# First batch ahead of the others in an attention and expert kernel, zero fills over two periods, and the rows of the maximum sent by ScalarE

**Profiler page.** The page is one execution under the profiler, slowest core; times in us unless marked ns, Lnnn a source line. Parts: engine busy times, 40 slices in busy tenths (PEclk is TensorE's granted clock), DMA queues, the critical chain, the costliest instruction groups (busy, mean ns, idle before and its releaser), DMA issues.

```text
span 754.6 us, 9956 instructions
## 1 busy us (share of the span) xinstructions
PE 521.3 (69%) x2442; PEld 300.5 (40%) x2442; DVE 304.7 (40%) x846; ACT 172.4 (23%) x396; POOL 330.8 (44%) x518
## 2 busy tenths in 40 slices
PE   0348408578786874796859878878788877777850
PEld 0223204334343432343324645545555544454530
DVE  7305105375647464557344133333332332323324
ACT  0010004243323242333411222222211211121210
POOL 0234201034838372766876400000317577847574
PEclk9999999776556555655559999999999999999995
DMA  5045982442533343221121587787889889979892
GB/s 194 2 83 123 385 235 58 56 119 47 113 89 92 102 102 92 79 78 64 58 110 48 174 252 245 244 262 238 269 265 275 275 269 281 280 251 283 265 282 71
DMA packets 74220, 128.42 MB, mean 170 GB/s; under 512 B 10505, under 2 KB 43530, under 8 KB 72786
## 3 DMA queue, kind: packets, MB, share of 16 engines
q1 hardware_dynamic: 62722, 92.97, 43.9%
q0 software_dynamic: 11184, 34.88, 13.2%
q10 hardware_dynamic: 288, 0.26, 0.1%
HBM read 86.42 MB, written 41.45 MB: 169 GB/s over the span
## 4 chain that ended last, share of the span: by engine, by line
DMA 34%; PE 20%; SPq 17%; DVE 11%; issue 9%; POOL 6%; ACT 2%; POOLq 0%; DVEq 0%
DMA XR<-tok_rows 17%; DMA YG<-mt 8%; PE pav L984 4%; DVE mx L705 4%; PE pt L1129 3%; DMA YG<-mrows_d 3%; SPq L326 3%; SPq L325 3%; PE ps L949 3%; DMA parts_d<-parts 3%; PE pt L970 3%; POOL tok_rows L445 2%; SPq L333 2%; SPq L338 2%; SPq L291 2%
## 5 line engine op out<-in xcount | busy, mean ns | idle before, releaser
L705 DVE TENSOR_REDUCE mx<-ps 128x2 f32<-128x512 f32 x128 | 85.8, 687 | 110.6 <-PE ps L949 108.7
L1114 PE MATMUL ps<-W,XT 128*128 128x352 f32 x356 | 122.2, 466 | 0.3 <-ACT XT L603 0.3
L567 ACT ACTIVATE PT<-pt 128x512 f32<-128x512 f32 x128 | 75.1, 596 | 145.9 <-PE pt L970 145.1
L970 PE MATMUL pt<-YG 79*128 79x256 bf16 x256 | 73.0, 393 | 48.7 <-DMA YG<-mt 47.7
L949 PE MATMUL ps<-YG 76*128 76x256 bf16 x256 | 73.8, 395 | 27.9 <-DVE mx L705 25.0
L1129 PE MATMUL pt<-W,INTT 88*128 88x256 f32 x352 | 91.2, 381 | 0.0
L884 DVE COPY YR<-pt 128x256 f32<-128x256 f32 x88 | 37.4, 425 | 120.9 <-PE pt L1129 120.9
L1107 PE MATMUL pj<-cs,XR 128*128 128x128 f32 x180 | 39.6, 303 | 63.3 <-DMA XR<-tok_rows 62.9
L508 POOL TENSOR_TENSOR poolpad<-powc 128x1 f32<-128x1 f32 x32 | 5.9, 198 | 163.2 <-DMA tok_rows<-YR 163.0
L445 POOL DMA_INDIRECT tok_rows<-h,idx x64 | 63.8, 997 | 18.4 <-issue 16.1
L511 POOL DMA_INDIRECT YG<-tok_rows,idxall x64 | 61.6, 963 | 19.3 <-issue 17.1
(11 more groups left out here) (176 smaller groups left out, 627.5 us busy)
## 6 DMA issues: line engine op xcount, KB each, us to landing
W<-wexp_dram SPq DMA_DIRECT2D x92, 352.0 KB, 3.4
W<-wdown_dram SPq DMA_DIRECT2D x92, 192.0 KB, 4.2
tok_rows<-zeros POOLq DMA_DIRECT2D x33, 512.0 KB, 10.5
XR<-tok_rows SPq DMA_DIRECT2D x92, 128.0 KB, 3.9
tok_rows<-YR SPq DMA_DIRECT2D x88, 128.0 KB, 3.7
YG<-parts_d SPq DMA_DIRECT2D x72, 64.0 KB
YG<-parts_d SPq DMA_DIRECT2D x24, 192.0 KB
parts_d<-parts SPq DMA_DIRECT2D x8, 384.0 KB, 2.8
```

What stands on the lines that cost most here:

```text
L567: nc.scalar.activation(PT[:, hp % QUAD, s, :, :], pt[:, n % 2, :].rearrange("p (h t) -> p h t", h=2), ACT.Exp).then_inc(S["probs_ready"], 1)
L705: v.tensor_reduce(mx[:, tt, 2 * u:2 * u + 2], ps[:, n % 2, :].rearrange("p (h s) -> p h s", h=2), AX.X, ALU.max).then_inc(S["s_used"], 1)
L970: last = mm(pt[:, n % 2, a * T:(a + 1) * T], Kst[:, b % AHEAD, head, s * P:(s + 1) * P], Qst[:, b % AHEAD, head, :], start=True, stop=True)
L1114: last = mm(ps[:, n % 2, 0:2 * I], XT[:, n % 2, k, :], W[:, n % NBUF, k * 2 * I:(k + 1) * 2 * I], start=(k == 0), stop=(k == KF - 1))
```

**Old kernel.**

| what | value |
|---|---|
| time, median of 3 runs | 757.08 us (756.99 to 760.37) |
| the profiled execution: its own time / its span | 756.91 us / 754.6 us |
| busy share: TensorE matmul, VectorE, ScalarE, GpSimd | 69%, 40%, 23%, 44% |
| first transposed scores of batch 0 (the chain) | 115.93 us |
| three transfers of `mt`, issue to landing, lowest / median / highest | 1.8 / 4.7 / 11.6 us |
| granted TensorE clock, 81 to 116 us / 218 to 256.6 us | 1.00 / 0.59 |
| TensorE and GpSimd busy in 218 to 256.6 us | 29.98 and 23.39 of 38.60 us |
| DMA share and rate, 81 to 116 us | 0.87, 290 GB/s |
| 19 zero fills of 512 KB each, issued by GpSimd | 70.09 to 80.37 us |

**Computes.**

```python
def layernorm(x):                              # over the last axis, eps 1e-5
    return (x - mean(x)) / sqrt(var(x) + 1e-5)

def attention(target, source, mask):           # 16 heads of 8; x is (8, 128, 256) = batch, channel, position
    q = Wq @ target + bq; k = Wk @ source + bk; v = Wv @ source + bv     # 128 x 128 weights
    dot = einsum('bhdt,bhds->bhts', q, k) / sqrt(8)
    m = mask[:, :, :, None] * mask[:, :, None, :]
    dot = m * dot - (1 - m) * 1e6
    return einsum('bhts,bhds->bhdt', softmax(dot, -1) * m, v)

def ffn(h):                                    # 1024 rows of 256; 64 experts, inner size 176, top 8
    s = sigmoid(h @ gate_w.T); c = s + e_bias
    # of 8 groups of 8 experts the 4 with the largest sum of their two best stay; of those the top 8 experts
    w = s[top8] / (sum(s[top8]) + 1e-20) * 2.5
    y = sum over the 8 of w * ((silu(h @ Wg.T) * (h @ Wu.T)) @ Wd.T)
    return y + (silu(h @ Sg.T) * (h @ Su.T)) @ Sd.T                      # shared expert, inner size 352

x = x + tanh(g_xattn) * attention(layernorm(x), ctx, mask)
x = x + tanh(g_ffn) * ffn(layernorm(x))
```

**Change tried.** The loads of x, the context and the mask are divided into batch 0 (first on SyncE's queue) and the seven others; VectorE takes batch 0's statistics alone and clears one of four value buffers before it goes on, and does the rest of its setting up after it has subtracted the first part of batch 0. GpSimd writes the constant rows of `Kst` (before: VectorE), takes the row scale of batch 0, and then that of the others. The 19 zero fills that GpSimd issued after the first stack, and the two of period 1, become 10 in period 0 and 11 in period 1. The three transfers of `mt` are issued by ScalarE behind its copy to `mt`, not by SyncE behind the stacks. In a period, `take_slots` of VectorE comes before `normalise_out`, and the first two scores of TensorE before `out_tokens`.

```diff
--- before.py
+++ after.py
@@ -39,6 +39,7 @@
 ROUNDS = TILES // NBUF
 FILL_ROWS = C * TOP // P
 FILL_FIRST = 16 * ((E + NBUF + FILL_ROWS) // NBUF)
+FILL_HALF = 10 * NBUF
 FILL_SIGNAL = 16 * (FILL_ROWS // NBUF)
 WG = KF * 2 * I
 WN = WG + 2 * T
...
@@ -256,14 +257,17 @@
 
         @block.sync
         def _(sp):
-            for dst, s in ((cs[:, :], cst), (ws[:, :], wsm), (bias[:, :, :], bv),
+            for dst, s in ((xall[:, 0, :], x[0, :, :]), (x1all[:, 0, :], ctx_in[0, :, :]),
+                           (ysh[:, 0, :], mask[0:1, :].broadcast_to([P, T]))):
+                sp.dma_start(dst, s).then_inc(S["first_in"], 16)
+            for dst, s in ((ws[:, :], wsm), (bias[:, :, :], bv), (cs[:, :], cst),
                            (ebb[:, :], eb.broadcast_to([P, E])),
                            (gates[:, 0:1], gx.broadcast_to([P, 1])), (gates[:, 1:2], gf.broadcast_to([P, 1]))):
                 sp.dma_start(dst, s).then_inc(S["const_in"], 16)
-            sp.dma_start(ysh[:, :, :].rearrange("p b t -> p (b t)"),
-                         mask.rearrange("b t -> (b t)").unsqueeze(0).broadcast_to([P, B * T])).then_inc(S["mask_in"], 16)
-            sp.dma_start(xall[:, :, :], x.rearrange("b c t -> c b t")).then_inc(S["x_in"], 16)
-            sp.dma_start(x1all[:, :, :], ctx_in.rearrange("b c t -> c b t")).then_inc(S["src_in"], 16)
+            sp.dma_start(ysh[:, 1:B, :].rearrange("p b t -> p (b t)"),
+                         mask[1:B, :].rearrange("b t -> (b t)").unsqueeze(0).broadcast_to([P, (B - 1) * T])).then_inc(S["mask_in"], 16)
+            sp.dma_start(xall[:, 1:B, :], x[1:B, :, :].rearrange("b c t -> c b t")).then_inc(S["x_in"], 16)
+            sp.dma_start(x1all[:, 1:B, :], ctx_in[1:B, :, :].rearrange("b c t -> c b t")).then_inc(S["src_in"], 16)
 
             def stack(b):
 
@@ -295,14 +299,6 @@
                     sp.dma_start(dst[QK_ROWS:ROWS, par, :, :], rows.unsqueeze(1).broadcast_to([MASK_ROWS, HEADS, T]))\
                       .then_inc(S["stacked"], 16)
 
-            def stack_max(b):
-
-                sp.wait_ge(S["mt_ready"], b + 1)
-                sp.nop(nofuse=True)
-                for i in range(PARTS):
-                    row = Qst[ROWS + i:ROWS + i + 1, b % AHEAD, :, :]
-                    sp.dma_start(row, mt[i * HEADS:(i + 1) * HEADS, :]).then_inc(S["max_stacked"], 16)
-
             sp.wait_ge(S["mrows_ready"], 1)
             sp.nop(nofuse=True)
             sp.dma_start(mrows_d, mrows[:, :]).then_inc(S["mrows_out"], 16)
@@ -310,13 +306,10 @@
             sp.nop(nofuse=True)
             for b in range(AHEAD - 1):
                 stack(b)
-            stack_max(0)
             sp.dma_start(shw[:, :], wshared).then_inc(S["shw_in"], 16)
             for b in range(B):
                 if b + AHEAD - 1 < B:
                     stack(b + AHEAD - 1)
-                if b + 1 < B:
-                    stack_max(b + 1)
 
             sp.wait_ge(S["etab_ready"], 1)
             tiles_used = sp.value_load(used[0:1, 0:1], min_val=LEAST_TILES, max_val=TILES)
@@ -357,17 +350,19 @@
 
         @block.gpsimd
         def _(pool):
-            nc.gpsimd.memset(zeros[:, :], 0.0).then_inc(S["pool_ready"], 1)
             nc.gpsimd.memset(powc[:, :], -0.5).then_inc(S["pool_ready"], 1)
+            nc.gpsimd.memset(minus[:, :], -1.0).then_inc(S["pool_ready"], 1)
             pool.wait_ge(S["pool_ready"], 2)
-            pool.wait_ge(S["ve1_ready"], 1)
-            nc.gpsimd.tensor_tensor(rs1[:, :], ve1[:, :], powc[:, :], ALU.pow).then_inc(S["rs1_ready"], 1)
-            pool.wait_ge(S["rs1_ready"], 1)
-            nc.gpsimd.memset(minus[:, :], -1.0)
-            nc.gpsimd.tensor_scalar(rsq[:, :], rs1[:, :], HD ** -0.5, None, ALU.mult).then_inc(S["rs1_ready"], 1)
-            pool.wait_ge(S["rs1_ready"], 2)
-
-
+
+            nc.gpsimd.memset(shared_sb[64:MAX_ROWS, n_stack // 2:n_stack], MINUS_PAIR).then_inc(S["ones_ready"], 1)
+            pool.wait_ge(S["ones_ready"], 1)
+
+            def row_scales(first, last, n):
+                pool.wait_ge(S["ve1_ready"], n + 1)
+                nc.gpsimd.tensor_tensor(rs1[:, first:last], ve1[:, first:last], powc[:, first:last], ALU.pow).then_inc(S["rs1_ready"], 1)
+                pool.wait_ge(S["rs1_ready"], 2 * n + 1)
+                nc.gpsimd.tensor_scalar(rsq[:, first:last], rs1[:, first:last], HD ** -0.5, None, ALU.mult).then_inc(S["rs1_ready"], 1)
+                pool.wait_ge(S["rs1_ready"], 2 * n + 2)
 
             def fill_rows(first, tiles):
                 for n in range(0, tiles, NBUF):
@@ -380,7 +375,7 @@
 
             def inputs(b):
 
-                if b == 0:
+                if b == 1:
                     pool.wait_ge(S["src_in"], 16)
                     pool.wait_ge(S["mask_in"], 16)
                 if b:
@@ -445,13 +440,14 @@
                     pool.indirect_dma_start(tok_rows, bass.IndirectOffsetOnAxis(idx[:, k:k + 1], 0), h[:, b % 2, :],
                                             None).then_inc(S["scattered"], 16)
 
+            row_scales(0, 1, 0)
+            inputs(0)
+            row_scales(1, B, 1)
             for b in range(AHEAD - 1):
-                inputs(b)
+                inputs(b + 1)
                 last_part(b)
-            inputs(AHEAD - 1)
-            pool.wait_ge(S["stacked"], STACK)
-            fill_rows(0, E + NBUF)
-            fill_rows(E + NBUF, FILL_ROWS)
+            nc.gpsimd.memset(zeros[:, :], 0.0).then_inc(S["pool_ready"], 1)
+            pool.wait_ge(S["pool_ready"], 3)
             for b in range(B):
                 if b >= 2:
                     take_index(b - 2)
@@ -467,7 +463,11 @@
                     inputs(b + AHEAD)
                 if b >= 2:
                     weights(b - 2)
-                if b:
+                if b == 0:
+                    fill_rows(0, FILL_HALF)
+                elif b == 1:
+                    fill_rows(FILL_HALF, E + NBUF + 2 * FILL_ROWS - FILL_HALF)
+                else:
                     fill_rows(b * FILL_ROWS + E + NBUF, FILL_ROWS)
                 if b:
                     slot_sums(b - 1)
@@ -523,6 +523,8 @@
                 act.wait_ge(S["v_proj"], b + 1)
                 if b >= AHEAD:
                     act.wait_ge(S["av_quad"], QUADS * (b - AHEAD + 1))
+                else:
+                    act.wait_ge(S["values_zeroed"], b + 1)
                 for s in range(2):
                     ins = nc.scalar.activation(values_of(b % AHEAD, s), vps[:, s, :].rearrange("p (q a d) -> p q a d", q=HH, a=2),
                                                ACT.Copy)
@@ -550,6 +552,10 @@
                 if b:
                     act.wait_ge(S["max_stacked"], 16 * PARTS * b)
                 nc.scalar.activation(mt[:, :], mtp, ACT.Copy).then_inc(S["mt_ready"], 1)
+                act.wait_ge(S["mt_ready"], b + 1)
+                for i in range(PARTS):
+                    row = Qst[ROWS + i:ROWS + i + 1, b % AHEAD, :, :]
+                    act.dma_start(row, mt[i * HEADS:(i + 1) * HEADS, :]).then_inc(S["max_stacked"], 16)
 
             def hidden_t(b):
                 act.wait_ge(S["ht_ready"], b + 1)
@@ -649,31 +655,43 @@
             v = nc.vector
             order = Order(dve, S["dve_order"])
             step = order.step
-            for dst, val in ((ones, 1.0), (gtop, -3.0e38), (cnt, 0.0), (lim, 0.0), (base, 0.0),
-                             (ntile, 0.0), (zer64, 0.0), (ecols, 0.0)):
-                step(v.memset(dst[:], val))
-            step(v.memset(etab[0:1, TILES:TILES + NBUF], 0))
-
-            v.memset(shared_sb[64:MAX_ROWS, n_stack // 2:n_stack], MINUS_PAIR).then_inc(S["ones_ready"], 1)
-            step(v.memset(Vz, 0.0))
-            for par in range(AHEAD):
-                for s in range(2):
-                    step(v.memset(values_of(par, s, HD), 1.0))
-            step(v.memset(oneb[:], 1.0))
+            def clear_values(par):
+                step(v.memset(Vz[:, par, :, :, :], 0.0))
+                for n in range(2):
+                    ins = v.memset(values_of(par, n, HD), 1.0)
+                    if n == 0:
+                        step(ins)
+                ins.then_inc(S["values_zeroed"], 1)
+
+            def statistics(b):
+                step(v.bn_stats(st1[:, :], xall[:, b, :]))
+                step(v.bn_aggr(mv1[:, b, :], st1[:, :]))
+
+            step(v.memset(ones[:], 1.0))
+            dve.wait_ge(S["first_in"], 48)
+            statistics(0)
+            v.tensor_scalar(ve1[:, 0:1], mv1[:, 0:1, 1], EPS, None, ALU.add).then_inc(S["ve1_ready"], 1)
+            clear_values(0)
             dve.wait_ge(S["const_in"], 16 * 6)
-            step(v.tensor_copy(upb[:, :], cs[:, C_UP:C_UP + P]))
-            step(v.tensor_copy(idb[:, :], ident))
             v.tensor_scalar(bias[:, 0, :], bias[:, 0, :], HD ** -0.5, None, ALU.mult).then_inc(S["bias_ready"], 1)
             dve.wait_ge(S["mask_in"], 16)
```

(36 more changed lines are left out.)

**Estimate beforehand.** Up to 116 us the kernel was taken to be bound by waits for loads and maximum rows, then mostly by TensorE at a granted clock of 0.59. Sum: 757 - 43 - 11 + 3 = 706 us, range 692 to 724.

**Effect.** Faster: a run takes 7.9% less time than it did.

The changed kernel takes 697.78 us (median of 4 runs, 696.77 to 698.62), against 757.04 us before; the ratio is 0.9208, 95% interval 0.9179 to 0.9238. The profiled execution of the changed kernel took 697.75 us, with a span of 695.9 us.

What follows compares the result with a forecast made beforehand.

Steps and rivals of the forecast that it cites:

- the head: Start of the kernel up to the first transposed scores: these start near 73 us, not 116, saving 43 us.
- the periods: Per-batch stretches after the start: vanished waits for the maximum rows give about 14 us, 11 us after losses of 2 and 1.
- the latter slowed by the fills: Before 116 us: the maximum rows wait on SyncE's queue behind the stacks of batches 1 and 2, batch 2's slowed by zero fills.
- My charge of 3 us for the fills: 21 zero fills beside the stacks of batches 3 and 4 need 38 us of DMA time, mostly hidden; 3 us charged.
- the orders within a period: In each batch's stretch: VectorE's slots taken ahead of the normalising lose 1 us in all; TensorE's order got no term.
- the issues on ScalarE: In the per-batch stretches: issuing the maximum rows' transfers on ScalarE loses 2 us of the 14 us gained.
- The strongest way to a slower kernel: Fills delay stacks and first scatter by 38 us, maximum rows wait 11 us in each of two periods: 766 us; slower 0.03.

**Why the prediction was right, and which of its terms were not.**

The forecast was 706 us, between 692 and 724; 697.8 us was measured.

- **Right: the head.** I forecast that the first transposed scores would move from 116 to 73 us, 43 us saved; they came at 71.7 us, 44.3 us saved, and all of it reached the end. The main cause of the measured 59 us is this head, with 44 of them, and it has two parts. Loading and normalising batch 0 alone brought the first projection from 29.85 to 11.31 us; with rows, fills and orders otherwise equal it was worth 16.5 us at the start of the transposed scores. Sending the rows of the maximum on ScalarE's queue took them out from behind the stack of batch 2. With them put back on SyncE's queue alone the kernel took 724.0 us (25 us more by the ratios), and the first transposed scores came at 87.6 us, 16 us later, after a wait of 12.02 us for those rows. With rows and fills both changed in the kernel before, and nothing else, those scores came 26.3 us sooner. The 1.5 us that are left of the 44.3 us lie between two kernels whose heads do the same work.

- **Right in the waits, wrong in what they bring: the periods.** I took 14 us for the vanished waits for the maximum (four waits of 3.7 us, which is 14.8 us), and the periods, taken in the traces from the copy to `mt` of batch 1 to that of batch 7, took 203.6 us and not 217.9 us, 14.3 us less. The waits did vanish, by 13.0 us. But 7.3 us of that came back as a longer wait for ScalarE's copy of the attention's output, so that TensorE's idle time fell by 5.6 us only. The other 8.7 us are busy time of the same matmuls at a higher granted clock (0.67, not 0.60), for which the prediction had no term. With only rows and fills changed in the kernel before, the waits for the maximum vanished just so and the periods took 221.8 us, no less than before. So it is luck that my 14 us for the waits equal the 14 us of the periods. With the rows alone back on SyncE's queue the periods took 219.5 us, and 206.5 us with the fills put back as well: in the periods the parts don't have one price each. What raised the clock stays open.

- **Right of the kernel before, but no cause of the gain: "the latter slowed by the fills".** With the rows behind the stacks, a burst of fills did cost the head 12.3 us (first transposed scores at 99.9 us, and at 87.6 us with the fills spread). But with the rows of the maximum on their own queue nobody waits for that stack in the head: with the 19 fills put back in a burst and nothing else the kernel took 699.2 us, ratio 0.9187 against 0.9208, no difference. My charge of 3 us for the fills in the periods was near: with the fills back in the head the periods took 198.2 us, 5.4 us less, while the copy of batch 1 came 8.4 us later. GpSimd waited 26.8 us in all for zero fills before its scatters.

- **Mis-sized: the orders within a period.** I counted the slots taken ahead of the normalising as a loss of 1 us, and TensorE's order as nothing. With both put back the kernel took 714.6 us: they gain 17 us. With TensorE's order alone put back it took 702.8 us, so 11 us go by VectorE's order and 6 us by TensorE's. The slots left a place in which the next scores stood behind them and went to one in which VectorE was idle. In the traces this took 5.8 us from TensorE's idle time and 4.4 us from the busy time of its matmuls. I had read only what the slots delay in their new place, not what they had held up in their old one.

- **Mis-sized: the issues on ScalarE.** I charged 2 us. Each group of three takes 1.8 to 3.5 us, ScalarE's copy of the attention's output stands behind it, and TensorE was idle for that copy for 14.3 us in all, against 5.7 us before; three of the four projections in the periods ran at the lower clock behind it. Most of that idle time replaced another: with the copy ahead of the issues the kernel took 696.2 us, ratio 0.9142 (0.9099 to 0.9184), at most a few us better.

The parts add up, by differences of ratios along one path from the kernel before to the changed one: rows and fills together 29 us, batch 0 ahead 13 us (16.5 us in the traces), the orders 17 us. That is 60 us, with 59.3 us measured. Within the 29 us the queue is the larger part: taken back alone it costs 25 us with the fills spread and 30 us with the fills in a burst. My periods came to 11 - 3 = 8 us and the traces show 14 us; this, and 1 us of the head, is why the time lies 8 us under the forecast. The strongest way to a slower kernel, fills that hold up the stacks and the scatter by 38 us, didn't come about: the rows of the first expert tile were asked for 58.9 us sooner.

The Trainium skill, in "DMA: Bandwidth & Descriptors", section "Issuing engines are not separate DMA queues", says that transfers started by different engines run on the same 16 DMA engines, and that issuing from several engines only saves the sequencer's issue time. Here the measured gain is larger than issue time. With the rows back on SyncE's queue they were issued 12.4 us after they were ready, 4.9 us of it while SyncE issued the transfers of batch 2's stack, and most of the rest while it waited, in the order of its program, for the stack of batch 1 and the parts of batch 2, and then they took 12.02 us to land. That the same page's section "Queues, rings and completion order" has each DMA engine take turns between queues is not tested by a run here: the rows landed in 1.8 to 10.1 us with a median of 5.4 us on ScalarE's queue, in 1.8 to 11.6 us with a median of 4.7 us in the kernel before, and in up to 12.9 us with a median of 7.0 us when they alone were back on SyncE's.

**What to carry to other kernels.**

A small transfer that gates the next stage belongs on a queue with no bulk transfers, and no waits for them, ahead of it; once it is there, bulk traffic from other queues may matter far less than the share of busy DMA engines suggests. When a piece of work is moved, price both places: what it delays in the new one and what was waiting behind it in the old one. An issue placed in front of a copy that another engine waits for moves the wait rather than removing it, so look at which wait ends last after the swap. And a wait that vanishes is not yet time gained: compare TensorE's whole idle time, its busy time for the same matmuls and the granted clock too.

**What the runs showed of the hardware that was not expected.**

The granted clock reads 1.00 all through the head, though the matmuls run at the lower of TensorE's two levels there. The changed kernel's windows over one projection in the head and one in the middle (us; PE busy and instructions, weight loads, three further engines, clock, DMA share, GB/s):

```profile
11.00:19.00 8.00, 7.54 (x16) 4.00 (x16) 5.47 (x15) 0.11 (x1) 0.21 (x1) 1.00 0.62 204
169.00:173.20 4.20, 4.16 (x19) 2.28 (x17) 1.89 (x7) 0.01 (x1) 0.20 (x1) 1.00 0.33 128
```

The same projection takes 7.5 us in one and under 4.2 us in the other (whose window holds three matmuls more), both at "1.00". The transposed scores show the same: a pair takes 0.63 us at 73 us and 0.38 us at 85 us.

```profile
73.33 0.63 PE L988 MATMUL pt<-YG 79*128 79x256 bf16 x2
...
84.98 0.38 PE L988 MATMUL pt<-YG 79*128 79x256 bf16 x2
```

So the level in the head is read from durations of known shapes, and the 1.00 that the table of before gives for 81 to 116 us isn't full speed: in that stretch too the projection's matmuls from the source took a mean of 715 ns, as they do in the head of the changed kernel.

The clock also followed a short idle time. TensorE stood idle for 3.1 us before the attention's transposes at 93.86 us, and the projection behind them ran at the lower level (a window of 94.7 to 102 us has 0.50); at 168.3 us it came to them without a wait, and the projection took 4.2 us.

```profile
94.70:102.00 7.30, 7.30 (x18) 3.90 (x16) 0.97 (x3) 0.00 (x0) 0.00 (x0) 0.50 0.90 332
```

With ScalarE's copy put ahead of the issues, TensorE came to all four projections in the periods after at most 0.2 us of idle time; two ran at the higher level throughout and two for a part of the way. In the changed kernel three of four ran at the lower one throughout, after 1.8 to 3.1 us. The length of this wait alone doesn't decide it: in the kernel before, TensorE had waited 0.7 us ahead of each of the four, and one ran at the higher level, one fell to the lower on the way, and two ran at the lower. What the level costs by itself was not priced by a run.
